# Reordering the first attention layer of a four-layer graph network on one core: loads, weight low parts, maxima, exponent buffers, and the gate's unfolded transposes

**Profile.** How to read it: one execution, slowest core, us unless ns; L and a number is a source line. 1 busy time by engine, 2 the same in 40 slices (tenths; PEclk the granted TensorE clock), 3 DMA queues, 4 the chain that set the end, 5 groups by cost and what they waited for, 6 DMA issues and landing times.

```text
span 795.0 us, 13675 instructions
## 1 busy us (share of the span) xinstructions
PE 721.6 (91%) x5029; PEld 633.9 (80%) x5035; DVE 535.9 (67%) x847; ACT 444.1 (56%) x577; POOL 475.2 (60%) x268
## 2 busy tenths in 40 slices
PE   7999999889999999998899999896959999897987
PEld 3579999857777789998677777796859699697966
DVE  7971256589999943128399999735686767786463
ACT  3942542488998945432699899643434244373321
POOL 0003783679999967873699999875502258248700
PEclk9999999999999999999999999997979999999898
DMA  8031453432133024552412211336300525103201
GB/s 333 1 120 62 142 194 120 108 84 49 41 79 120 1 81 159 199 186 83 129 41 63 57 40 40 139 140 239 100 20 35 191 101 195 45 2 125 75 20 40
DMA packets 19636, 79.45 MB, mean 100 GB/s; under 512 B 3584, under 2 KB 4480, under 8 KB 19328
## 3 DMA queue, kind: packets, MB, share of 16 engines
q1 hardware_dynamic: 18304, 72.70, 28.2%
q10 hardware_dynamic: 1280, 6.03, 1.9%
HBM read 65.35 MB, written 0.79 MB: 83 GB/s over the span
## 4 chain that ended last, share of the span: by engine, by line
PE 59%; DVE 24%; issue 6%; POOL 5%; ACT 4%; DMA 1%; SPq 0%; DVEq 0%; ACTq 0%; POOLq 0%
PE ps L291 11%; PE ps L293 11%; PE ps L292 11%; PE ps L548 8%; PE ps L564 6%; DVE prod L1434 5%; POOL fold L1200 3%; PE ps L450 2%; ACT ps L962 2%; DVE ru L1742 2%; DVE h2H L1288 1%; PE ps L573 1%; DVE upd L1377 1%; PE ps L451 1%; PE ps L787 1%
## 5 line engine op out<-in xcount | busy, mean ns | idle before, releaser
L1184 POOL TENSOR_TENSOR wL<-wraw,wH 128x1536 fp32r<-128x1536 f32 x67 | 235.9, 3524 | 227.3 <-ACT wH L860 227.0
L1200 POOL TENSOR_TENSOR fold<-prod 128x512 f32<-128x512 f32 x176 | 219.5, 1279 | 21.3 <-PE ps L564 14.0
L1434 DVE TENSOR_TENSOR prod<-ps,qT 128x1024 f32<-128x1024 f32 x192 | 223.6, 1218 | 12.8 <-PE ps L564 8.1
L962 ACT ACTIVATE ps<-ps,bcol 128x1024 f32<-128x1024 f32 x192 | 204.8, 1089 | 20.9 <-PE ps L548 20.4
L548 PE MATMUL ps<-sel,lhs 128*128 128x512 f32 x384 | 139.6, 447 | 17.3 <-DVE prod L1434 12.8
L860 ACT CAST wH<-wraw 128x1536 fp32r<-128x1536 f32 x70 | 103.4, 1479 | 48.1 <-PE ps L293 47.5
L291 PE MATMUL ps<-wH,hTH 128*128 128x256 f32 x384 | 110.0, 286 | 3.6 <-DVE hTL L1284 2.8
L564 PE MATMUL ps<-eye,fold 128*128 128x128 f32 x704 | 108.2, 277 | 2.5 <-POOL fold L1200 2.2
L293 PE MATMUL ps<-wH,hTL 128*128 128x256 f32 x384 | 109.5, 285 | 0.0
L292 PE MATMUL ps<-wL,hTH 128*128 128x256 f32 x384 | 109.5, 285 | 0.0
L564 PEld LDWEIGHTS ps<-eye,fold 128*128 128x128 f32 x704 | 88.4, 147 | 20.8 <-POOL fold L1200 2.1
(11 more groups left out here) (241 smaller groups left out, 1475.8 us busy)
## 6 DMA issues: line engine op xcount, KB each, us to landing
wraw<-in_weights SPq DMA_DIRECT2D x70, 768.0 KB, 4.3
lhs<-qgH SPq DMA_DIRECT2D x32, 96.0 KB, 2.8
lhs<-qgL SPq DMA_DIRECT2D x32, 96.0 KB, 2.4
lhs<-hgH SPq DMA_DIRECT2D x14, 192.0 KB, 2.7
lhs<-hgL SPq DMA_DIRECT2D x14, 192.0 KB, 3.2
arow<-in_att ACTq DMA_DIRECT2D x3, 768.0 KB, 5.7
arow<-in_att ACTq DMA_DIRECT2D x1, 2048.0 KB, 7.1
qT<-in_qT SPq DMA_DIRECT2D x1, 1536.0 KB, 9.5
```

The costliest lines, as they stand in the source:

```text
L962: act.activation(z, z, ACT.Sigmoid, bias=bcol[:, 12 + ft:13 + ft]).then_inc(S("sig_ready"), 1)
L1184: pool.tensor_tensor(wL[:, i % SPL, :], wraw[:, i % RAW, :], f(wH[:, i % SPL, :]), ALU.subtract)\
L1200: pool.tensor_tensor(fold[:, k % FR, :], src[:, 0:CH // 2], src[:, CH // 2:CH], ALU.add)\
L1434: dve.tensor_tensor(prod[:, k % PR, :].rearrange("p (l n) -> p l n", n=NB), banks(2 * (k % ZR), 2).rearrange("p (l n) -> p l n", n=NB), q. ...
```

**Starting point.**

- measured, median of 3: 796.8 us (795.42 to 797.29)
- profiled execution, its time / its span: 796.84 us / 795.0 us
- granted TensorE clock, mean: 0.972
- busy: PE, DVE, ACT, POOL: 721.6, 535.9, 444.1, 475.2 us
- chain of waits, shares: PE 59%, DVE 24%, issue 6%, POOL 5%, ACT 4%
- gate's transposes: 166.8 to 512 us of the span
- first attention layer, from its normalisation to its result: 544 to 632 us
- its matrix loop for the second step: from 601.27 us
- POOL's low parts there, start and length: 561.88, 566.15, 570.43, 609.49 (3.5 us each); 614.63 (two, 6.96 us)
- POOL's last low parts of the second attention layer: 746.88 and 751.16 (3.50 us each)

**Reference program.**

```python
def _gate(h, q, Wg, bg, Wq, bq):                       # layer 0, twice
    hg = h3 @ Wg[:, :F].T;  qg = q @ Wg[:, F:].T + bg
    attn = sigmoid(hg[:, :, None, :] + qg[:, None, :, :])
    qi = einsum('bnlf,blf->bnf', attn, q)
    ...
def gat_layer(x, W, a_src, a_dst, bias, src, dst, heads, out_c, concat):   # layers 1 and 2
    h = (x @ W).reshape(n, heads, out_c)
    al_s = einsum('nhc,hc->nh', h, a_src); al_d = einsum('nhc,hc->nh', h, a_dst)
    e = leaky_relu(al_s[src] + al_d[dst], 0.2)
    m = segment_max(e, dst); ex = exp(e - m[dst]); z = segment_sum(ex, dst)
    out = segment_sum(h[src] * (ex / (z[dst] + 1e-16))[:, :, None], dst)
    return (out.reshape(n, heads * out_c) if concat else out.mean(axis=1)) + bias
```

**Patch.** Eight edits. The four constant rows of attention layer 1 are loaded by SyncE's queue, between two weight blocks, instead of by ScalarE's, and ScalarE loads the exponential's table before the head tiles. GpSimd holds three low parts back: block 50 until the last terms of layer 1, block 53 until the second step's weights of layer 1, block 69 until those of layer 2. ScalarE makes a weight's high part before it stores a column tile. There are four exponent buffers instead of three. The maxima of heads 4 to 7 come behind the leaky relus of heads 2 and 3, and the terms are formed in three calls. In the gate, the first four of the eight unfolded transposes are issued one step earlier, before the next arguments.

```diff
-ES = 3
+ES = 4
...
-            weights(done, NBLK)
+            weights(done, G1A + 3 + RAW)
+            sp.wait_ge(S("x_ready"), 2)
+            for dst, name, sem in ((arow1[:, :, 0:D], "att11", "arow1_in"), (b1row[:], "b1row", "b1row_in"),
+                                   (arow2[:], "att12", "arow2_in"), (brow[:], "brow1", "brow_in")):
+                sp.dma_start(dst, ins[name].partition_broadcast(P)).then_inc(S(sem), 16)
+            weights(G1A + 3 + RAW, NBLK)
...
-                def reduce(c, gb, k):
+                def reduce(c, gb, k, part=None):
...
                     if kb in UNF:
-                        pe.wait_ge(S("mul_ready"), c + 1)
+                        if part == 0:
+                            pe.wait_ge(S("mul_ready"), c + 1)
...
-                    for s in range(n):
+                    for s in range(n) if part is None else range(part * n // 2, (part + 1) * n // 2):
...
-                    m.then_inc(S("red_done"), 1)
+                    if part != 0:
+                        m.then_inc(S("red_done"), 1)
...
-                            reduce(c0 + r, b0 + r // CPB, r % (2 * CPB))
+                            reduce(c0 + r, b0 + r // CPB, r % (2 * CPB), 1 if r % CPB in UNF else None)
+                        if (r + 1) % CPB in UNF and (r + 1 >= 0 or not first_pair):
+                            reduce(c0 + r + 1, b0 + (r + 1) // CPB, r + 1, 0)
...
                 for j in range(3 * k // UPB):
+                    act.wait_ge(S("w_used"), i0 + j + 1)
+                    split_hi(i0 + j + 3)
                     for cb in range(2):
                         if ends[cb] == j:
                             store_tile(first + cb, ubank(layer, cb), cb)
-                    act.wait_ge(S("w_used"), i0 + j + 1)
-                    split_hi(i0 + j + 3)
...
-                table(ACT.Exp)
                 for step in order.split():
...
-                     "x": lambda h: exps_N(h, h % ES, h, 1 if h < 2 else 2),
+                     "x": lambda h: exps_N(h, h % ES, h, min(h // 2, 2) + 1),
...
-            act.wait_ge(S("x_ready"), 2)
-            load_att1(ins["att11"])
-            load_att2(ins["att12"], 0)
-            act.dma_start(b1row[:], ins["b1row"].partition_broadcast(P)).then_inc(S("b1row_in"), 16)
-            load_bias(ins["brow1"])
             ln(1)
             ln_relu(1)
+            table(ACT.Exp)
             tiles_heads(G1A)
...
             for i in range(G1A + 3, G2B + 3):
+                if i == G1B + 2:
+                    pool.wait_ge(S("c2_ready"), 3)
+                if i == G2A + 2:
+                    pool.wait_ge(S("pT_ready"), H1 + 2)
                 split_lo(i)
...
             for i in range(G2B + 6, NBLK):
+                if i == GCN + 2:
+                    pool.wait_ge(S("pT_ready"), H1 + 4)
                 split_lo(i)
...
-                     "L": lrelu, "V": evict, "N": normalise, "E": elu, "K": elu_lo}[step[0]](int(step[1]))
+                    ... "C": lambda q: terms_N((0, 2, 4)[q], (2, 4, 8)[q]), ...
...
-            attention_N("M0 M1 C0 L0 L1 M2 M3 M4 M5 M6 M7 C1 V0 L2 V1 L3 V2 L4 V3 L5 V4 N0 L6 V5 E0 L7 V6 V7 "
+            attention_N("M0 M1 C0 L0 L1 M2 M3 C1 L2 L3 V0 M4 M5 V1 M6 M7 C2 L4 V2 L5 V3 L6 V4 N0 L7 V5 E0 V6 V7 "
                         "K0 N1 K1 N2 E1 K2 K3")
```

More of the change, by code:

```diff
@@ L612, in _ @@
                 for r in range(2 * CPB - LAGR, 2 * CPB):
-                    reduce(base + 6 * CPB + r, g * B + 7, r)
+                    reduce(base + 6 * CPB + r, g * B + 7, r, 1 if r % CPB in UNF else None)
+                    if (r + 1) % CPB in UNF:
+                        reduce(base + 6 * CPB + r + 1, g * B + 7, r + 1, 0)
                 gather(g * B * 3 + 23, 1)
@@ L1119, in attention_1 @@
                 small_rows(4 + k, 0, 0, N)
-                exps_N(H1 + k, 0, 0, 3 + k)
+                exps_N(H1 + k, 0, 0, 4 + k)
             def load_att1(att):
@@ L1126, in load_att2 @@
             def load_att2(att, steps_done):
-                if steps_done:
-                    act.wait_ge(S("gt_ready"), steps_done)
+                act.wait_ge(S("gt_ready"), steps_done)
                 act.dma_start(arow2[:], att.partition_broadcast(P)).then_inc(S("arow2_in"), 16)
@@ L1631, in attention_N @@
                 for step in order.split():
-                    {"M": lambda h: maxima_N(h, h // 2, row(h), 0), "C": lambda q: terms_N((0, 2)[q], (2, 8)[q]),
+                    {"M": lambda h: maxima_N(h, h // 2, row(h), 0), "C": lambda q: terms_N((0, 2, 4)[q], (2, 4, 8)[q]),
                      "L": lrelu, "V": evict, "N": normalise, "E": elu, "K": elu_lo}[step[0]](int(step[1]))
```

**Outcome.** Faster: a run takes 0.86% less time than it did.

The changed kernel takes 787.84 us (median of 11 runs, 786.72 to 790.70) beside 795.43 us for the kernel before (median of 11, 791.69 to 799.26): a ratio of 0.9914, 95% interval 0.9893 to 0.9935, so 5.2 to 8.5 us less. Both kernels scatter by several us, and the granted TensorE clock goes with it: of seventeen later executions of the kernel before, the fastest took 791.19 us at a mean granted clock of 0.985 and the slowest 799.49 us at 0.970. The profiled execution of the change took 790.42 us, 6.4 us less than the one of before.

What follows compares the result with a forecast made beforehand. Waits around both attention layers were taken to run through VectorE; in the gate VectorE is nearly full, TensorE close behind. From 796.8 us, 1.0 + 1.0 + 1.3 + 1.7 + 1.5 - 0.1 = 6.4 us less gives 790.4, range 786.8 to 794.0.

Steps and rivals of the forecast that it cites:

- Loads: Front of layer 1: with four loads on SyncE's queue, about 1.0 of VectorE's 1.37 us wait for square roots is won.
- Target terms: Layer 1's target terms, 1.93 us beside a GpSimd subtraction: holding the low part back gives about 1.0 us, row copy then last.
- One-headed steps: Before the last step of each attention layer: holding GpSimd's low parts back wins 1.3 and 1.7 us.
- Order of the heads: Heads: VectorE no longer waits for transposes between evictions, largest such wait 1.62 us; 1.5 us won for all.
- Buffers: Heads: four buffers, with the maxima spread, end VectorE's waits for transposes; they share the 1.5 us, no size of their own.
- Gate: Gate: TensorE runs without a gap, so issuing four transposes earlier delays the next arguments and ends at the same time: 0.
- The way to the other side: Later arguments cost 0.4 us in each of 16 graphs, held low parts block bias addition 2 us each: 800.8 us; slower 0.04.
- Stores: Storing tiles later costs 0.1 us.

**Why the prediction was right, and which of its terms were not.**

The forecast was 790.4 us, 6.4 us less, range 786.8 to 794.0; measured were 787.84 us, 7.6 us less by the medians, and 5.2 to 8.5 us by the interval of the ratio. The forecast started from 796.8 us, the median of three executions; over eleven it is 795.43.

The main cause is that work on VectorE's path around the attention layers no longer stands behind other engines. This is 4.5 of the 6.4 us between the two profiled executions: the stage in which four constant loads left ScalarE's queue, ahead of the square roots, became 2.2 us shorter, and the three stages in which GpSimd's low parts were held back 2.4 us together. The new order of the heads won 0.3 us, and the halved transposes of the gate about 1.1 us by the trace. Timed alone, the loads are the largest part (3.2 to 6.6 us less), while the held low parts are not clear of zero (0.4 us more to 2.9 us less). That the sum came out is in part luck: terms that were too large met terms that were too small. TensorE's clock, which the forecast left out, is behind the miss of the order and 0.7 us of the miss of the loads.

- **Loads, forecast 1.0 us; the stage won 2.2.** The forecast held that VectorE's wait of 1.37 us for square roots, which stood behind the loads on ScalarE, would mostly go. That was worth 1.5 us. The other 0.7 us is the clock: ahead of the transposes TensorE had paused 4.18 us, the granted clock was 0.50 (1.2 GHz) while it made them, and with the pause of 2.53 us most ran at 2.4 GHz. The kernel before with that pause filled by idle matmuls, loads unmoved, won the same 0.7 us there (3.71 instead of 4.39 us). The Trainium skill ("TensorE: Matmul & The Clock Gate", Part 1) says that the array's clock is halved when it has been idle and comes back with activity; these rows agree. The loads' timed gain is larger than their stage, and what is beyond it stays open. Half-clock stretches move from one kernel to the next: the matrix loop behind took 15.7 or 18.1 us in kernels that don't differ ahead of it.
- **Target terms, forecast 1.0 us; won 0.3.** The forecast held that a VectorE operation of a few elements beside a GpSimd subtraction is stretched and on the path. It went from 1.93 to 0.17 us as foreseen. But the score row's matmuls and its copy on ScalarE end just behind it: with GpSimd held back, VectorE waits 1.7 us for that copy. The forecast named the copy as the next limit and set its end too early.
- **One-headed steps, forecast 1.3 and 1.7 us; won 0.75 and 1.3.** The forecast held that VectorE's small operations, stretched beside GpSimd's subtractions (1.51 instead of 0.15 us in layer 1), end last there. They are stretched no more (what the forecast read as 1.84 us of issue in layer 2 is the end of one that took 3.45 us), but twenty keep-warm matmuls of 4.57 us stand ahead of the transposes, and they now end last. With fifteen, both steps got 0.65 us shorter in the changed kernel and not at all in the kernel before (9.27 and 9.81 us). The step that failed is reading only the releaser of before, and not what would end next.
- **Order of the heads, forecast 1.5 us; won 0.3.** The forecast held that VectorE would no longer wait for transposes between the evictions. Three such waits (0.83, 1.04 and 0.36 us) are gone, and the first normalisation came 1.4 us sooner; the fourth grew from 1.62 to 3.10 us. Ahead of it TensorE pauses for the exponential of head 6, 2.89 us before and 2.96 us after the change, and behind this pause 39 matmuls keep it busy 5.9 us at a granted clock of 0.71 before and 7.0 us at 0.58 after: that is the 1.1 us lost again. It is no accident of one execution: this part took 10.0 to 10.2 us in all six kernels with the old order and 11.0 to 11.3 us in all five with the new order and the pause. With twelve idle matmuls in the pause the clock stayed at 1.00, the 39 took 4.3 us, and this part took 8.53 instead of 11.21 us. The forecast looked for VectorE's waits alone. Why the clock stayed low for longer in the new order is not shown.
- **Buffers.** The forecast gave the four buffers a share. With three in the new order the stretch from the first maximum to the first normalisation was 15.79 us, the same as with four: they are worth nothing here.
- **Gate, forecast 0; won about 1.1 us.** The forecast held that issuing four of eight transposes earlier only changes the order of TensorE's work. That TensorE has no gap there was right, and so was that the later arguments are harmless: ScalarE waits 0.25 instead of 0.21 us for them. But eight transposes in a row keep the next arguments back 0.79 us and two fours 0.36 and 0.35 us, and this 0.08 us comes back in each of 16 graphs. The gate's edit alone measured 1.5 to 4.1 us, more than that; the rest is open.
- **The way to the other side** (arguments late in every graph, bias addition blocked, 800.8 us) did not come about. The bias addition of 1.75 us starts first, and it is GpSimd that waits: its held subtraction takes 4.88 instead of 3.5 us, where nothing needs it soon.
- **Stores, forecast 0.1 us lost; nothing was seen of it.** ScalarE is through with them before the one-headed step's row copy in both layers. This edit was not run alone.

The four parts measured alone (gate 0.9965, loads 0.9938, held low parts 0.9985, order 0.9981) add to 1.3% and the whole to 0.86%. With intervals of about 0.2% each the difference is at the edge of what noise allows; the stages of the traces show no part that hinders another.

**What to carry to other kernels.**

When a stretched operation is taken off the path, look up what ends next, fixed rows of keep-warm matmuls included: here they hid 0.65 us in each of two steps until they were cut to what the new wait needs. When an order makes one engine finish sooner, look for the pauses that are left on TensorE and at the granted clock behind them, and fill or feed them: in the changed kernel a pause of 3 us, which the kernel before has too, cost 2.7 us, more than the order had won, and a reorder that feeds TensorE there, with fifteen and twenty-three keep-warm matmuls, reached 782.8 us. Long subtractions on GpSimd did no harm here where VectorE's operations read PSUM.

**What was not expected of the hardware.**

A VectorE operation of two columns that reads and writes SBUF can be held up for the whole of a GpSimd subtraction, and the profile shows it as a longer operation, not as idle time ahead of it. In layer 2 of the kernel before, timelines of VectorE and GpSimd:

```profile
751.22 3.45 DVE L1551 TENSOR_SCALAR ald<-al 128x2 f32<-128x2 f32 x1
```

```profile
751.16 3.50 POOL L1184 TENSOR_TENSOR wL<-wraw,wH 128x1536 fp32r<-128x1536 f32 x1 [0.78 <-ACT wH L860]
```

Both end within 0.01 us of 754.67, and without GpSimd beside it the operation takes 0.17 us. The other way round, in the changed kernel, the bias addition of layer 1 starts first (at 621.03 us, the subtraction at 621.19): it takes its usual 1.75 us, and the subtraction 4.88 instead of 3.50. Operations with an operand in PSUM (maxima 0.42, leaky relus 0.87 for two) kept their length beside it. So did a reduction from SBUF to SBUF, inside a subtraction from 570.43 to 573.93 us in the kernel before:

```profile
571.44 0.26 DVE L1520 TENSOR_REDUCE al<-alp 128x32 f32<-128x96 f32 x1
```

The Trainium skill ("SBUF — State Buffer", "SBUF: two separate sides") describes a port pair shared by the two engines as an exclusive lock, for which GpSimd and a VectorE operation in a two-port mode or with two SBUF inputs compete; whichever starts first holds it for the whole instruction. These lines agree.

Eight transposes in a row took TensorE longer than two rows of four with other matmuls between (0.79 beside 0.71 us), and a gap of 0.30 us on VectorE in layer 2 came and went with an order that was changed in layer 1 only. Neither was taken further.
